# Feed-forward work in items of up to 512 tokens instead of 256, in a four-layer transformer kernel

## What was changed

An item now takes up to 512 tokens: the 16 shared pieces of 256 become 8 quads of 512, and an expert's 1280 slots are cut into chunks of 512, 384 and 384 in place of five of 256. A layer has 32 items where it had 56. Five quads stand ahead of the first chunk in both layers, so 2560 tokens in layer 0, as before, and 2560 in layer 1, where it was 2816; three quads stand behind the last chunk. Each of the four inner blocks of 128 (a quarter of the inner width) has a bank of its own, used by every item, and a signal of its own to silu and back. The buffers for loaded and outgoing rows hold one expert in three parts. The last item of layer 0 is no longer finished wholly in the first step of attention B: its `first_mm` and the item before it come ahead of it. The steps of routing and of the tail are placed at other items.

```diff
-CH = 2
-CHUNKS = CAP // P // CH
+TILES = CAP // P
+SIZES = (4, 3, 3)
+FIRST = (0, 4, 7)
+CHUNKS = len(SIZES)
 NCH = E * CHUNKS
-PIECES = T // (CH * P)
-FRONT = (10, 11)
+PIECES = PAIRS
+FRONT = (5, 5)
 ITEMS = PIECES + NCH
-SLOT_TILES = E * CHUNKS * CH
-RING = 5
-ROWS = 10
+SLOT_TILES = E * TILES
+RING = CHUNKS
+ROWS = 2 * RING
+WIDE = 4 * P
...
+def tiles_of(c):
+    return SIZES[c % CHUNKS]
+
+
+def slot_tile(c):
+    return TILES * (c // CHUNKS) + FIRST[c % CHUNKS]
+
+
+def scattered(g):
+
+    return 16 * tiles_of(g) * (g // RING + 1) if g >= 0 else 0
+
+
+def width(l, w):
+
+    return WIDE if piece_of(l, w) is not None else P * tiles_of(w - FRONT[l])
...
-            xg = shared_place.enter_context(nc.sbuf_tensor("xg", [P, RING, CH, XR], F32))
-            yo = shared_place.enter_context(nc.sbuf_tensor("yo", [P, RING, CH, D], F32))
+            xg = shared_place.enter_context(nc.sbuf_tensor("xg", [P, TILES, XR], F32))
+            yo = shared_place.enter_context(nc.sbuf_tensor("yo", [P, TILES, D], F32))
...
-        hT = sb("hT", [P, 2, FT, CH * P])
+        with ExitStack() as shared_place:
+            wq, wk, wv, wo, wo_m = (shared_place.enter_context(nc.sbuf_tensor(name, [P, D], F32)) for name in ("wq", "wk", "wv", "wo", "wo_m"))
+            wT = shared_place.enter_context(nc.sbuf_tensor("wT", [P, 3, D], F32))
+        hT = sb("hT", [P, 2, FT, WIDE])
...
-        TAIL_SCALE = {54: (0, 1), 55: (2, 3, 4)}
+        TAIL_SCALE = {ITEMS - 2: (0,), ITEMS - 1: (1, 2, 3, 4)}
...
-                rows = x_slots[CH * P * c:CH * P * (c + 1), :].rearrange("(p j) d -> p (j d)", j=CH)
-                sp.dma_start(xg[:, g % RING, :, :].rearrange("p j d -> p (j d)"), rows).then_inc(gat[g % RING], 16)
+                r, n = g % RING, tiles_of(c)
+                rows = x_slots[P * slot_tile(c):P * (slot_tile(c) + n), :].rearrange("(p j) d -> p (j d)", j=n)
+                sp.dma_start(xg[:, FIRST[r]:FIRST[r] + n, :].rearrange("p j d -> p (j d)"), rows).then_inc(gat[r], 16)
...
-                for j in range(CH):
+                for j in range(tiles_of(c)):
                     pool.indirect_dma_start(y_rows, bass.IndirectOffsetOnAxis(ap=row_cur[:, g % ROWS, j:j + 1], axis=0),
-                                            yo[:, g % RING, j, :], None, bounds_check=2 * T - 1, oob_is_err=False
+                                            yo[:, FIRST[g % RING] + j, :], None, bounds_check=2 * T - 1, oob_is_err=False
                                             ).then_inc(sca[g % RING], 16)
...
-                    m = pe.transpose(XT[c % 2][:, j * P:(j + 1) * P], xg[:, g % RING, j, 0:D], ident[:, :])
+                for j in range(tiles_of(c)):
+                    m = pe.transpose(XT[c % 2][:, j * P:(j + 1) * P], xg[:, FIRST[g % RING] + j, 0:D], ident[:, :])
...
+                N = width(l, w)
                 for f in range(FT):
-                    bk = HB[2 * (w % 2) + f // 2]
+                    need(pe, S.h_ready, FT * (n - 1) + f + 1)
+                    if w == 0 and l == 0:
+
+                        if f == 0:
+                            pe.wait_ge(S.gT_ready, SEQS)
+                            pe.wait_ge(S.v_ready, SEQS)
+                        elif f == 2:
+                            pe.wait_ge(S.placed, PLACED * (PAIRS - 3) + 1)
+                        elif f == 3:
+                            pe.wait_ge(S.probs_ready, SEQS - 1)
+                    if w == 0 and l == 1 and f % 2 == 0:
+                        pe.wait_ge((S.amax_done, S.exp_done)[f // 2], 3 * GRP * SEQS)
                     for p, (wp, xp) in enumerate(((1, 0), (0, 1), (0, 0))):
-                        m = pe.matmul(bk[:, (f % 2) * 256:(f % 2) * 256 + 256], wt[:, wp, f * P:(f + 1) * P],
-                                      xT_hl[:, w % 2, xp, :], start=(p == 0), stop=(p == 2))
-                m.then_inc(S.h_done, 1)
+                        m = pe.matmul(HB[f][:, 0:N], wt[:, wp, f * P:(f + 1) * P], xT_hl[:, w % 2, xp, 0:N],
+                                      start=(p == 0), stop=(p == 2))
+                    m.then_inc(S.h_done, 1)
...
-                pe.wait_ge(S.h_ready, n + 1)
                 need(pe, S.yo_ready, n - 1)
                 if w == 0:
                     pe.wait_ge((S.probs_ready, S.ot_ready)[l], SEQS)
@@ -954,8 +978,10 @@
                     pe.wait_ge((S.attn_added, S.xb_added)[l], SEQS)
                 elif w == 4:
                     pe.wait_ge(S.lead, LEAD * (PAIRS * (l + 1) - 1) + 2)
-                for j in range(CH):
+                for j in range(width(l, w) // P):
                     for f in range(FT):
+                        if j == 0:
+                            pe.wait_ge(S.h_ready, FT * n + f + 1)
                         m = pe.matmul(yb(w, l)[:, j * P:(j + 1) * P], hT[:, w % 2, f, j * P:(j + 1) * P], wt[:, f, :],
...
-                            first_mm(0, ITEMS - 1)
-                            pe.wait_ge(S.vb_ready, 1)
-                            second_mm(0, ITEMS - 2)
                             pe.wait_ge(S.qk32_ready, 1)
                             second_mm(0, ITEMS - 1)
...
                 first_mm(1, 0)
                 first_mm(1, 1)
-                second_mm(1, 0)
                 counts(n - 1, MB)
                 pe.wait_ge(S.on_ready, SEQS)
                 r_transpose(n)
+                second_mm(1, 0)
+                r_logits(n)
                 first_mm(1, 2)
-                r_logits(n)
                 second_mm(1, 1)
+                counts(n, MB)
                 first_mm(1, 3)
                 second_mm(1, 2)
-                counts(n, MB)
-
-            moe(0, 0, ITEMS - 1)
+
+            moe(0, 0, ITEMS)
             keep_busy(16)
-            pe.wait_ge(S.yo_ready, ITEMS - 2)
+            pe.wait_ge(S.yo_ready, ITEMS - 1)
...
-                act.wait_ge(S.h_done, n + 1)
                 need(act, S.yo_done, n - 1)
+                N = width(l, w)
                 for f in range(FT):
-                    a = act.activation(hT[:, w % 2, f, :], HB[2 * (w % 2) + f // 2][:, (f % 2) * 256:(f % 2) * 256 + 256],
-                                       ACT.Silu, bias=bias_T[:, b0 + f:b0 + f + 1])
-                a.then_inc(S.h_ready, 1)
+                    act.wait_ge(S.h_done, FT * n + f + 1)
+                    act.activation(hT[:, w % 2, f, 0:N], HB[f][:, 0:N], ACT.Silu, bias=bias_T[:, b0 + f:b0 + f + 1]
+                                   ).then_inc(S.h_ready, 1)
...
             def x_split(l, w):
-                n, p = ITEMS * l + w, piece_of(l, w)
-                need(dve, S.h_done, n - 1)
+                n, p, N = ITEMS * l + w, piece_of(l, w), width(l, w)
+                need(dve, S.h_done, FT * (n - 1))
                 if p is not None:
-                    dve.wait_ge(S.xn2T_ready, PAIRS * l + p // 2 + 1)
-                    src = xnT_all[:, CH * P * p:CH * P * (p + 1)]
+                    dve.wait_ge(S.xn2T_ready, PAIRS * l + p + 1)
+                    src = xnT_all[:, WIDE * p:WIDE * (p + 1)]
                 else:
                     c = w - FRONT[l]
                     dve.wait_ge(S.xg_tr, NCH * l + c + 1)
-                    src = bank[4 + c % 2][:, 0:CH * P]
-                dve.tensor_copy(xT_hl[:, w % 2, 0, :], src).then_inc(S.xT_hi, 1)
+                    src = bank[4 + c % 2][:, 0:N]
+                dve.tensor_copy(xT_hl[:, w % 2, 0, 0:N], src).then_inc(S.xT_hi, 1)
                 dve.wait_ge(S.xT_hi, n + 1)
-                dve.tensor_tensor(xT_hl[:, w % 2, 1, :], src, xT_hl[:, w % 2, 0, :].bitcast(F32), ALU.subtract).then_inc(S.xT_ready, 1)
+                dve.tensor_tensor(xT_hl[:, w % 2, 1, 0:N], src, xT_hl[:, w % 2, 0, 0:N].bitcast(F32), ALU.subtract).then_inc(S.xT_ready, 1)
...
-                need(dve, sca[g % RING], 32 * (g // RING))
-                e = c // CHUNKS
-                dve.tensor_tensor(yo[:, g % RING, :, :], rows, b2_b[:, e:e + 1, :].broadcast_to([P, CH, D]), ALU.add
+                need(dve, sca[g % RING], scattered(g - RING))
+                e, r, k = c // CHUNKS, g % RING, tiles_of(c)
+                dve.tensor_tensor(yo[:, FIRST[r]:FIRST[r] + k, :], rows, b2_b[:, e:e + 1, :].broadcast_to([P, k, D]), ALU.add
...
-                    if w < FRONT[l] and w % 2 == 0:
-                        bias_add(l, w // 2)
-                    if w == (4, 5)[l]:
+                    if w < FRONT[l]:
+                        bias_add(l, w)
+                    if l == 0 and w == 2:
+                        w1_split(0)
+                    if l == 0 and w == 3:
                         for k in range(LIMITS):
-                            limits(l, k)
-                    elif w == (5, 6)[l]:
-                        w1_split(E * l)
-                    if c in (21, 26, 31) and 5 + (c - 21) // 5 >= (FRONT[l] + 1) // 2:
-                        bias_add(l, 5 + (c - 21) // 5)
-                    if c % CHUNKS == 3 and 0 <= c < NCH - CHUNKS:
+                            limits(0, k)
```

(93 more changed lines are left out.)

18 lines of the change are left out of this document (2 added, 16 removed).

## What the kernel has to compute

```python
# feed-forward: N = 4096 tokens, H = 128, F = 512, E = 8 experts, capacity = 1280 slots an expert
logits = x @ router_w
combine, dispatch = _top2_gating(logits, capacity)          # two experts a token
expert_in = jnp.einsum('nec,nh->ech', dispatch, x)
hmid = jax.nn.silu(jnp.einsum('ech,ehf->ecf', expert_in, w1) + b1[:, None, :])
expert_out = jnp.einsum('ecf,efh->ech', hmid, w2) + b2[:, None, :]
y = jnp.einsum('nec,ech->nh', combine, expert_out)
shared = jax.nn.silu(x @ sw1 + sb1) @ sw2 + sb2
out = y + 0.1 * shared

x = x + attn_a(layernorm(x))
x = x + ffn(layernorm(x))
x = x + attn_b(layernorm(x))
x = x + ffn(layernorm(x))
```

## Where the time went without the edit

| what | value |
|---|---|
| time, median of 3 runs | 796.18 us (795.18 to 797.37) |
| span of the profiled execution | 793.4 us |
| time of TensorE matmuls, busy | 722.6 us (91%) |
| VectorE, ScalarE, GpSimd, busy | 63%, 56%, 56% |
| chain of waits, share of TensorE | 58% |
| of it `second_mm` (L959) / `first_mm` (L938) | 22% / 18% |
| TensorE busy from 190 to 250 us (chunks, layer 0) | 60.0 of 60 us |
| TensorE busy from 100 to 190 us (front and first chunks, layer 0) | 78.6 of 90 us, granted clock 0.94 |
| TensorE busy from 640 to 760 us (chunks, layer 1) | 120.0 of 120 us |
| TensorE busy from 760 to 794 us (end) | 27.9 of 34 us |

### Profiler output for the unedited kernel

The page is one execution under the profiler, slowest core; times in us unless marked ns, Lnnn a source line. Parts: engine busy times, 40 slices in busy tenths (PEclk is TensorE's granted clock), DMA queues, the critical chain, the costliest instruction groups (busy, mean ns, idle before and its releaser), DMA issues.

```text
span 793.4 us, 18466 instructions
## 1 busy us (share of the span) xinstructions
PE 722.6 (91%) x6320; PEld 657.1 (83%) x6320; DVE 496.4 (63%) x1581; ACT 448.2 (56%) x1148; POOL 444.0 (56%) x564
## 2 busy tenths in 40 slices
PE   6888779699999998799999998999979999999997
PEld 5777679699999998577777776777759999999996
DVE  5877674244444446678888889877767445444436
ACT  3555354244444443587877878787745444446644
POOL 7367767155655571154544767777767255555550
PEclk9999999899999999799999999999999999999999
DMA  7898111233333322433432344223101233333219
GB/s 251 278 314 189 43 44 51 69 104 104 93 100 107 94 82 89 151 88 105 128 116 87 118 118 154 91 89 118 53 26 47 79 93 99 101 92 106 87 31 317
DMA packets 70437, 89.37 MB, mean 113 GB/s; under 512 B 13016, under 2 KB 54586, under 8 KB 70248
## 3 DMA queue, kind: packets, MB, share of 16 engines
q1 hardware_dynamic: 60144, 70.56, 29.6%
q0 software_dynamic: 9216, 17.34, 6.5%
q10 hardware_dynamic: 984, 0.29, 0.2%
HBM read 49.63 MB, written 39.67 MB: 113 GB/s over the span
## 4 chain that ended last, share of the span: by engine, by line
PE 58%; POOL 5%; DVE 5%; DMA 5%; issue 4%; SPq 4%; ACT 2%; POOLq 0%; DVEq 0%; ACTq 0%
PE bank L959 22%; PE bank L938 18%; PE bank L1044 4%; SPq L427 3%; DMA qc<-qk_rows 3%; PE bank L909 2%; POOL pt L697 2%; PE bank L1003 2%; POOL x_slots L596 2%; PE bank L1021 2%; PE bank L1025 2%; DVE negp L1937 2%; PE bank L999 1%; DVE x L1923 1%; PE bank L1004 1%
## 5 line engine op out<-in xcount | busy, mean ns | idle before, releaser
L1311 ACT ACTIVATE hT<-bank,bias_T 128x256 f32<-128x256 f32 x448 | 175.7, 475 | 199.7 <-PE bank L938 199.7
L627 POOL DMA_INDIRECT y_rows<-yo,row_cur x160 | 157.9, 987 | 143.2 <-DVE yo L1835 116.4
L596 POOL DMA_INDIRECT x_slots<-xr,slot_u x128 | 131.3, 1025 | 50.2 <-issue 32.0
L1937 DVE TENSOR_REDUCE negp<-bank 128x2 f32<-128x512 f32 (+1 forms) x192 | 129.5, 685 | 45.8 <-PE bank L1004 26.8
L959 PE MATMUL bank<-w_s,hT 128*128 128x128 f32 x1280 | 155.9, 275 | 0.0
L959 PEld LDWEIGHTS bank<-w_s,hT 128*128 128x128 f32 x1280 | 150.0, 192 | 0.0
L697 POOL TENSOR_SCALAR_AFFINE_SELECT pt<-pt 128x512 f32<-128x512 f32 x128 | 86.2, 681 | 91.4 <-ACT pt L1383 91.1
L938 PE MATMUL bank<-xT_hl,w_hl 128*128 128x256 f32 x960 | 135.0, 290 | 1.8 <-DVE xT_hl L1709 1.8
L1383 ACT ACTIVATE pt<-bank 128x512 f32<-128x512 f32 x192 | 107.8, 596 | 41.8 <-PE bank L1025 39.7
L1835 DVE TENSOR_TENSOR yo<-bank,b_b 128x256 f32<-128x256 f32 x80 | 34.0, 425 | 147.0 <-PE bank L959 147.0
L938 PEld LDWEIGHTS bank<-xT_hl,w_hl 128*128 128x128 f32 x960 | 120.4, 191 | 2.4 <-issue 2.4
(11 more groups left out here) (220 smaller groups left out, 1224.0 us busy)
## 6 DMA issues: line engine op xcount, KB each, us to landing
xg<-x_slots SPq DMA_DIRECT2D x80, 136.0 KB, 2.2
w_s<-in_L_ffn_w SPq DMA_DIRECT2D x32, 256.0 KB, 3.2
qk_rows<-qks SPq DMA_DIRECT2D x16, 512.0 KB, 4.1
bdk<-qk_rows SPq DMA_DIRECT2D x192, 32.0 KB
qc<-qk_rows SPq DMA_DIRECT2D x48, 128.0 KB, 2.9
x_slots<-xg SPq DMA_DIRECT2D x1, 5440.0 KB, 21.3
y_rows<-xg SPq DMA_DIRECT2D x1, 4096.0 KB, 16.4
yab<-y_rows SPq DMA_DIRECT2D x16, 256.0 KB, 3.4
```

Source lines behind the costliest of these rows:

```text
L596: pool.indirect_dma_start(x_slots, bass.IndirectOffsetOnAxis(ap=slot_u[:, c, t:t + 1], axis=0), xr[:, t, :], None, bounds_check=E * CAP - ...
L627: pool.indirect_dma_start(y_rows, bass.IndirectOffsetOnAxis(ap=row_cur[:, g % ROWS, j:j + 1], axis=0), yo[:, g % RING, j, :], None, bounds ...
L1311: a = act.activation(hT[:, w % 2, f, :], HB[2 * (w % 2) + f // 2][:, (f % 2) * 256:(f % 2) * 256 + 256], ACT.Silu, bias=bias_T[:, b0 + f:b ...
L1937: dve.tensor_reduce(dst, AB[(g + k) % 2][:, :].rearrange("p (j k) -> p j k", j=heads), AX.X, ALU.max, negate=True).then_inc(S.amax_done, 1)
```

## Measured

The edit cost 1.3% of the run time.

The changed kernel takes 806.78 us (median; 805.93 to 809.37) beside 796.77 us for the kernel before on the same chip. The ratio is 1.0134, with a 95% interval of 1.0101 to 1.0167: it is slower by about 10 us. The profiled execution after has a span of 804.7 us, 11.3 us above the 793.4 of before; the profiled execution of before was the fastest of its four timed runs, so the medians lie closer together (10.0 us).

The account below looks back on a forecast made before the run. The prediction took TensorE, never idle in the chunk stretches, as the bound there, with the first chunk waiting for dispatch. Losses of 11.9 us less 7.5 saved gave 4.4, eased to 3: 799.0 us, range 791.5 to 805.5.

Parts of the forecast that it names:

- the second product of the last item in front: Between the first chunk and the last: a quad's leftover second_mm loses 1.8 us in each layer.
- The front's savings are worth nothing, as the chunks wait for dispatch: Ahead of the first chunk: TensorE comes some 5 us earlier in layer 1 and waits, so nothing is gained.
- Fewer, wider matmuls save 7.5 us: Behind the front, both layers: 444 fewer first_mm matmuls, each carrying 12.5 ns beside its columns; 7.5 us taken as saved.
- a worked 5.6: Matmul saving behind the front: 228 fewer in layer 0 and 216 in layer 1, 444 x 12.5 ns = 5.6 us.
- a 10 without a working: Upper end of the matmul saving behind the front: up to 10 us if only the short matmul waits for its weights.
- the case of a wide matmul with nothing beside its columns: Strongest opposite case: 512-column matmuls save 10 us, layer 1 keeps its clock, about 793 us; faster by over 0.3%: chance 0.28.
- Longer first transposes and splits, 0.8 us in layer 0 alone: At the first chunk of layer 0: longer first transposes and splits lose 0.8 us.
- The quad's first product ahead of the last chunk's second one, 1.3 us a layer: At the last chunk of each layer: a quad's first_mm ahead of that chunk's second_mm loses 1.3 us.
- One more row scatter on the chain that ends the kernel, 1.3 us: End of layer 1: the scatter loses 1.3 us; likewise 1.3 us in layer 0, in the way of attention B.
- A lower clock behind the new idle time, 2.3 us: Layer 1, behind TensorE's new idle time: a lower clock, as layer 0 shows, loses about 2.3 us.
- took 1.4 us off its sum: Whole kernel: the summed loss of 4.4 us was lowered to a likeliest 3 us, as the clock may hold.
- 11.9 lost less 7.5 saved: Whole kernel: losses of 5.2 us in layer 0 and 6.7 in layer 1, less 7.5 saved: 4.4 us lost.

## Afterwards

### Why the prediction was wrong

The prediction said 799.0 us, from 791.5 to 805.5, most likely slower. The kernel is slower, at 806.8 us, above that range: the direction was right, and a loss of some 3 us was forecast where 10 were measured.

**The main cause**, which the prediction had in its sum: in each layer the time runs from the last dispatched row, over the first chunk, to the last row that comes back, and the second product of the last item in front stands between the first chunk and the last one. With quads it is 3.57 us long instead of 1.79. Since TensorE is now early in layer 1 and idles 5.36 us for the rows, the first chunk there also starts at the low clock (its first product takes 4.71 us instead of 2.97). By the traces these are 2 x 1.78 us for the longer piece, 1.7 us for the clock in layer 1 and 0.4 in layer 0: 5.7 of the 11.3 us by which the two profiled executions differ, the largest share. With nothing changed but this piece put into the idle time, the kernel took 796.52 us instead of 806.78, level with the kernel before (795.93); the same edit in the kernel before gave 1.7 us. So 7.6 us of the gain belong to the wide items, with an uncertainty of some 4 us; the chunk stretches of the traces give 7.1. That is more than 5.7 because in layer 1 the edit takes the whole piece off the chain, also the 1.79 us that stood there before, when TensorE had no idle time to put it in.

The rest of the 11.3 us: 2.75 us for a later start of the first chunk in the two layers, 2.6 up to the last add for a quad's first product ahead of the last chunk's second one, 2.0 behind the last add, 2.25 for a later last row of dispatch in layer 0, and 2.9 saved by `first_mm`; what is left is another 1.1 saved in small pieces.

Step by step:

- *The front's savings are worth nothing, as the chunks wait for dispatch.* Right. TensorE came early and waited, in layer 1 by 5.36 us against some 5 forecast. With a sixth quad in front, 6.2 us of the idle time of layer 0 were filled and its stretch of chunks did not move (144.03 and 144.02 us): idle time ahead of a wait for data costs nothing by itself.
- *Fewer, wider matmuls save 7.5 us.* This is the step that failed most: 7.5 us was taken, between a worked 5.6 and a 10 without a working, and 2.9 us were measured. The 12.5 ns beside the columns of a 256-column matmul did not stay fixed: 384 columns took 176 ns, where a column a cycle at 2.4 GHz (the prediction's estimate) makes 160, and 512 took 229 ns, where it makes 213. So 16 ns stand beside the columns of the wide ones, and an expert's `first_mm` went from 7.15 to 6.97 us. Over 16 experts that is 2.9 us. The prediction also counted the quads behind the chunks, which are not on the chain. It had weighed the case of a wide matmul with nothing beside its columns, and not the one in which it carries more.
- *Longer first transposes and splits, 0.8 us in layer 0 alone.* Too small, and missing for layer 1. From the last dispatched row to the first chunk's first product the two layers lost 1.65 and 1.10 us: the load of four tiles instead of two (2.85 us, where one of two takes 2.13), four transposes ahead of the split instead of two, two splits of 0.70 us instead of 0.42.
- *The quad's first product ahead of the last chunk's second one, 1.3 us a layer.* The piece is on TensorE as said, but with all of its 2.75 us put behind, the last add came 2.7 us earlier and the last scatter only 0.9 to 1.1 us, since GpSimd takes 1.28 us for each row scatter and was not done with the chunk before. So the term was somewhat too large: at most 1.1 us a layer reach the chain.
- *One more row scatter on the chain that ends the kernel, 1.3 us.* Measured 1.73 us from the last add to the end in layer 1. In layer 0, where 1.3 us were forecast too, the time from there to attention B's first scores grew by 0.26 only.
- *A lower clock behind the new idle time, 2.3 us.* Measured 1.7 us in layer 1, as the stretch of chunks showed when the idle time was filled and the clock held (141.74 us instead of 143.47). The mechanism was right; the prediction then took 1.4 us off its sum because the clock might hold, and it did not.
- *Not forecast:* the last row of dispatch in layer 0 left 2.25 us later. Some 1.5 us of it go with the granted clock at the end of attention A (0.50 in this execution, 0.95 in that of before): two executions of the kernel before's work up to there differ by 1.47 us in the same way. The other 0.8 us stay open.

The sum was 11.9 lost less 7.5 saved. Measured by the two traces it is 14.2 lost less 2.9 saved. Of the 6.9 us between the two results 4.6 are the saving, taken at more than twice its size, 2.25 the later last row, and 1.95 the later start of the first chunks; the other terms were together 1.9 us too large. So the sum of the losses came out nearly whole in part because its errors went both ways. By the Trainium skill, page "TensorE: Matmul & The Clock Gate", section "Back-to-back issue gap", the gap of an isolated warm matmul is N / 2.4 + 2.5 ns for N columns, so its fixed part is 2.5 ns whatever its width. By the rows of this case that part is 12.5, 16 and 16 ns at 256, 384 and 512 columns, each in a stream in which every matmul has weights of its own; the measurement decides. The same page, in "What's actually happening", calls the low clock the default state that activity releases; the 4.71 us of the first product behind 5.36 us of idle time, with a granted clock of 0.65 from 631 to 640 us, agree with it.

### What to carry to other kernels

Before widening items, follow the chain of waits through both ends of the stretch, not only through its steady part: a wider item makes every piece at an end longer (the first load, transposes and split, the product left over from the item before, the last scatter), and most of these are paid, while the steady part saves only what stands beside the columns of its matmuls, here 0.18 us of 7.15 for each expert. Where an engine waits for data, work that is already possible belongs ahead of the wait; moving the last front item's second product there was worth 10 us here, and 1.7 us in the kernel before, which had less idle time. Filling 6.2 us of idle time with work that is not on the chain moved nothing in layer 0; in layer 1 it gave 2.3 us, with the clock that held.

### What the hardware showed unexpectedly

- Taking a column a cycle at 2.4 GHz (an estimate), the time beside the columns of a matmul in back-to-back streams grew from 12.5 ns (256 columns, 119 ns in all) to 16 ns (384 and 512, 176 and 229 ns), for products whose weights change each time.
- Ten us of dummy products held the granted clock at 1.00, and gaps of 1.86 and 1.37 us with seven transposes between them were still followed by 0.61 in layer 0. In layer 1 of the same execution gaps of 0.59 and 1.37 us were followed by 1.00. What decides between the two was not tested.
- The granted clock from 96 to 104 us was 0.95 in one execution and 0.50 in another of the same work, and the last row of dispatch, some 40 us later, left 1.47 us apart.
- GpSimd issued one scatter of 128 rows each 1.28 us (0.97 and a pause of 0.30) however early its data was there.
